# A two-layer kernel: row statistics of the second layer taken in the first layer's steady stage, with a reordered start and last chunk

### Which function is being tuned?

```python
x = x + _L0_attn_ref(_layernorm(x), ...)   # state-space layer
x = x + _L0_ffn_ref(_layernorm(x), ...)    # routed experts and a shared expert

# _L0_attn_ref
zxbcdt = x @ W_in + b_in                    # z, x, B, C, dt
xBC = silu(causal_conv4(xBC) + conv_b)
y = _ssd(x_ssm, dt, a, b_mat, c_mat, D_param, dt_bias)   # chunks of 128, 64 heads of 16
y = y * silu(z)
y = y * rsqrt(mean(y * y) + EPS) * norm_w
return y @ W_out + b_out

# _L0_ffn_ref
topk_idx, topk_w = _gate(x, gate_w, gate_bias)      # 4 of 32 experts
out = _moe(x, topk_idx, topk_w, w1, w2, w3)
shared = silu(x @ shared_gate) * (x @ shared_up) @ shared_down
```

### What was edited?

The statistics of each chunk's output rows are taken on VectorE from the SBUF tile `x2o`, in the pipeline's steps, and kept in `early.mv`. The statistics of the four early tiles and the twelve in the second layer are gone; there GpSimd takes all twelve roots at once and VectorE only normalises. In the start the weight loads are reordered, the transposes of the parameters come behind that of the first tile, ScalarE waits for the head vectors later, the bias of dt is added later and the first step length is computed ahead of the first convolution. The gains of W_out are multiplied in on GpSimd. The last chunk has an order of its own on VectorE: it forms half of quarter 1's differences and adds the skip term; TensorE projects half 1 before half 0, into another bank. The loads of the four early tiles go ahead of that chunk's quarter 1. Routing's order on ScalarE and TensorE changes slightly.

```diff
             load_x(0)
             load_w(DT0, PROJ, wdt_in)
+            load_wx(0)
             load_wx(2)
-            load_wx(0)
+            load_w(B0, DT0, wbc_in)
             load_wz(1)
             load_x(1)
             load_wx(1)
-            load_w(B0, DT0, wbc_in)
             load_wz(0)
...
                 cum_back(s - 1, 0)
+                if s == CHUNKS:
+                    load_early_rows()
                 cum_back(s - 1, 1)
...
-                if here(n) and carried(n):
+                if here(n) and carried(n) and n != LAST:
                     wait(off_ev[h], carries(n))
                     wait(dx_rd, n + 1)
...
             def early_root():
 
-                wait(e_var, 1)
+                wait(next_var, BATCH)
...
+            def norm_gains(half):
+
+                wait(wout_in, 16)
+                wait(vset, 1)
+                for k in range(4 * half, 4 * half + 4):
+                    ins = nc.gpsimd.tensor_tensor(wout[:, k, :], wout[:, k, :],
+                                                  cols[:, 60 + k:61 + k].to_broadcast([P, HID]), ALU.mult)
+                ins.then_inc(params, 1)
...
-                if s == CHUNKS + 1:
+                if s == 0:
+                    norm_gains(0)
+                    norm_gains(1)
+                if s == BATCH + 4:
                     early_root()
...
-            act.wait_ge(heads_in, 16 * 3)
-            nc.scalar.activation(neg_a[:, :], neg_a[:, :], ACT.Exp).then_inc(aset, 1)
             act.wait_ge(consts, 4)
+
+            def decay_rates():
+
+                wait(heads_in, 16 * 3)
+                nc.scalar.activation(neg_a[:, :], neg_a[:, :], ACT.Exp).then_inc(aset, 1)
...
                 take_xnT(s + 1)
+                if s == -1:
+                    decay_rates()
                 tanh_x(s, 0)
                 decays(s - 1, 0)
-                differences(s - 1, 1, 0)
+                if s == CHUNKS:
+                    last_decays()
+                else:
+                    differences(s - 1, 1, 0)
...
-                decays(s - 1, 1)
+                decays(s - 1, 1, PH // 2 if s == CHUNKS else 0)
...
-                square(s - 1, 0)
-                square(s - 1, 1)
+                if s == CHUNKS:
+                    square(s - 1, 1)
+                    square(s - 1, 0)
+                else:
+                    square(s - 1, 0)
+                    square(s - 1, 1)
...
+            def next_stats(n):
+
+                if here(n):
+                    wait(x2_rd, n + 1)
+                    nc.vector.bn_stats(next_stat[:, :], x2o[:, n % 2, :]).then_inc(next_rd, 1)
+                    wait(next_rd, n + 1)
+                    nc.vector.bn_aggr(early.mv[:, n, :], next_stat[:, :]).then_inc(next_var, 1)
...
+            def last_chunk():
+
+                n = LAST
+                last_differences()
+                out_rows(n - 1)
+                silu_z(n, 0)
+                last_masked()
+                next_stats(n - 1)
+                carried_y(n, 1)
+                carried_y(n, 0)
+                last_skip(1)
+                last_skip(0)
+                masked(n, 1, PH // 2)
+                add_diag(n, 1)
+                gate_y(n, 1)
+                add_diag(n, 0)
+                gate_y(n, 0)
...
                 scale_x(s - 1, 0)
+                if s == CHUNKS:
+                    last_chunk()
+                    return
                 out_rows(s - 2)
+                if s == CHUNKS + 1:
+                    next_stats(LAST)
...
                 dt_in(s + 1)
+                if s < CHUNKS:
+                    next_stats(s - 2)
                 carried_y(s - 1, 1)
                 carried_y(s - 1, 0)
+                if s == -1:
+                    steplen(0)
                 convolve_x(s + 1, 0)
...
-                steplen(s + 1)
-                if s == CHUNKS:
-                    early_stats()
+                if s > -1:
+                    steplen(s + 1)
...
-            pe.wait_ge(rows_in, 16 * 6)
-            nc.tensor.transpose(bank[0][:, 0:ROWS], rows[:, :], ident[0:ROWS, 0:ROWS])
-            pe.wait_ge(drow_rd, 1)
-            nc.tensor.transpose(bank[0][:, D0:D0 + KI], drow[:, :], ident[0:KI, 0:KI]).then_inc(cols_ps, 1)
-            pe.wait_ge(vset, 1)
...
+                if s == CHUNKS:
+                    project_out(LAST, 1)
+                    sum_columns(LAST)
+                    project_out(LAST, 0)
+                    return
                 project_out(s - 1, 0)
...
             for s in range(-3, CHUNKS + 4):
                 step(s)
+                if s == -2:
+                    turn_parameters()
...
-            def norm_root(b):
-
-                wide = slice(BATCH * b, BATCH * b + BATCH)
-                on.wait_ge(var_rd, b)
+            def norm_roots():
+
+                rest = slice(BATCH, CHUNKS)
...
+            norm_roots()
...
-            spread_of(1)
             normed(1)
...
-            spread_of(2)
             normed(2)
...
-            spread_of(3)
             gated(3)
             normed(3)
```

More of the change, by code:

```diff
@@ L59 @@
 XNT, DT, BC, CUM, CB, SQ, OUT = 5, 3, 3, 0, 4, 4, 7
+LAST = CHUNKS - 1
+LAST_OUT = 5
 Z, X, XT = (5, 6), (6, 4, 2), (3, 1)
@@ L261, in mamba_stage @@
         mv = sb("mv", [P, 2])
+        next_stat = sb("next_stat", [P, 6])
         carrier = sb("carrier", [P, 1])
@@ L299, in mamba_stage @@
         wdt_in = sem("wdt_in"); wbc_in = sem("wbc_in"); wz_in = sems("wz_in", 2); wx_in = sems("wx_in", XG)
-        wout_in = sem("wout_in"); rows_in = sem("rows_in"); heads_in = sem("heads_in"); bo_in = sem("bo_in"); zero_st = sem("zero_st"); zero_set = sem("zero_set"); early_ld = sem("early_ld")
-        e_stat = sem("e_stat"); e_var = sem("e_var"); e_add = sem("e_add"); e_root = sem("e_root"); e_xn = sem("e_xn")
+        wout_in = sem("wout_in"); rows_in = sem("rows_in"); heads_in = sem("heads_in"); bo_in = sem("bo_in"); zero_st = sem("zero_st"); zero_set = sem("zero_set"); early_ld = sem("early_ld"); early_x = sem("early_x")
+        e_add = sem("e_add"); e_root = sem("e_root"); e_xn = sem("e_xn")
         e_gw = sem("e_gw"); e_gwT = sem("e_gwT"); e_turn = sem("e_turn"); e_xnT = sem("e_xnT"); e_pad = sem("e_pad")
@@ L329, in mamba_stage @@
         rstd2_rd = sem("rstd2_rd"); dx_rd = sem("dx_rd"); yd_rd = sems("yd_rd", 2)
+        last_seg = sem("last_seg"); last_l = sem("last_l"); next_rd = sem("next_rd"); next_var = sem("next_var")
         first_rd = sem("first_rd"); conv_set = sem("conv_set")
@@ L432, in step, with load_early_rows @@
                 clear_rows(s)
-            def load_early():
+            def load_early_rows():
                 wait(xnT_ps, CHUNKS)
-                sp.dma_start(early.xn[0:EXPERTS, :], gate_w).then_inc(early_ld, 16)
                 wait(bc_ps, CHUNKS)
@@ L445, in load_early @@
                     wait(x2_st[c % 2], 16 * (c // 2 + 1))
-                    sp.dma_start(early.x2i()[:, c, :], x2_rows[c, :, :]).then_inc(early_ld, 16)
+                    sp.dma_start(early.x2i()[:, c, :], x2_rows[c, :, :]).then_inc(early_x, 16)
+            def load_early():
+                sp.dma_start(early.xn[0:EXPERTS, :], gate_w).then_inc(early_ld, 16)
                 sp.dma_start(early.gbias(), gate_bias.rearrange("(a n) -> a n", a=1).to_broadcast([P, EXPERTS]))\
@@ L457, in _ @@
             sp.wait_ge(zero_st, 16 * 2 * CHUNKS)
-            sp.wait_ge(early_ld, 16 * 7)
+            sp.wait_ge(early_x, 16 * 4)
+            sp.wait_ge(early_ld, 16 * 3)
         @block.gpsimd
@@ L642, in differences, with decays, last_decays @@
                         ins.then_inc(seg_rd, 1)
-            def decays(n, q):
+            def decays(n, q, first=0):
                 if here(n):
                     wait(seg_rd, segs[n, q])
-                    nc.scalar.activation(L[:, q, :, :], L[:, q, :, :], ACT.Exp, scale=-1.0).then_inc(l_rd[q], 1)
+                    piece = L[:, q, first:PH, :]
+                    nc.scalar.activation(piece, piece, ACT.Exp, scale=-1.0).then_inc(l_rd[q], 1)
+            def last_decays():
+                wait(last_seg, 1)
+                piece = L[:, 1, 0:PH // 2, :]
+                nc.scalar.activation(piece, piece, ACT.Exp).then_inc(last_l, 1)
             def tanh_bc(n):
@@ L825, in silu_bc, with masked @@
                                                    in1=cvbc[:, 1, :], op0=ALU.add, op1=ALU.mult).then_inc(bct_rd, 1)
-            def masked(n, q):
+            def masked(n, q, first=0):
                 if here(n):
@@ L831, in masked, with last_differences, last_masked, last_skip @@
                     wait(cbm_rd, n + 1)
-                    piece = L[:, q, :, :]
-                    nc.vector.tensor_tensor(piece, piece, cbm[:, n % 2:n % 2 + 1, :].to_broadcast([P, PH, P]),
+                    piece = L[:, q, first:PH, :]
+                    nc.vector.tensor_tensor(piece, piece, cbm[:, n % 2:n % 2 + 1, :].to_broadcast([P, PH - first, P]),
```

(97 more changed lines are left out.)

### What did one profiled run look like?

How to read it: one execution, slowest core, us unless ns; L and a number is a source line. 1 busy time by engine, 2 the same in 40 slices (tenths; PEclk the granted TensorE clock), 3 DMA queues, 4 the chain that set the end, 5 groups by cost and what they waited for, 6 DMA issues and landing times. The chain is left out here.

```text
span 1001.7 us, 21618 instructions
## 1 busy us (share of the span) xinstructions
PE 947.4 (95%) x8058; PEld 772.7 (77%) x8058; DVE 725.9 (72%) x1899; ACT 580.1 (58%) x1490; POOL 372.4 (37%) x270
## 2 busy tenths in 40 slices
PE   4998999999999999999999769899999999999994
PEld 4986887788779878877887438677878888888882
DVE  5799999999999999999998656887222222222696
ACT  0598999998999999898999911111012222222000
POOL 2053465336525543663366520666601111111000
PEclk9899999999999999999999869999999999999997
DMA  9646646575675567455747709835289999963895
GB/s 310 249 162 184 208 153 203 202 232 174 203 224 177 203 206 224 157 179 221 235 141 231 244 11 355 315 115 192 71 301 349 361 340 364 355 213 142 303 358 190
DMA packets 91700, 226.75 MB, mean 226 GB/s; under 512 B 12739, under 2 KB 29199, under 8 KB 81099
## 3 DMA queue, kind: packets, MB, share of 16 engines
q1 hardware_dynamic: 83056, 211.66, 63.0%
q0 software_dynamic: 7680, 13.31, 3.5%
q10 hardware_dynamic: 858, 0.40, 0.1%
HBM read 174.81 MB, written 62.65 MB: 237 GB/s over the span
## 5 line engine op out<-in xcount | busy, mean ns | idle before, releaser
L638 ACT ACTIVATE L<-L,cum_s 128x128 f32<-128x128 f32 x1024 | 310.3, 393 | 14.8 <-DMA L<-cum_rows 14.8
L1139 PE MATMUL bank<-xnT,win 128*128 128x131 f32 (+1 forms) x2304 | 281.5, 280 | 0.0
L1139 PEld LDWEIGHTS bank<-xnT,win 128*128 128x128 f32 x2304 | 269.9, 194 | 8.9 <-issue 8.9
L536 POOL TENSOR_TENSOR L<-L,cbm 128x2048 f32<-128x2048 f32 x32 | 145.7, 4556 | 4.0 <-ACT L L648 3.9
L1272 PE MATMUL bank<-wout,y 128*128 128x512 f32 x256 | 120.4, 615 | 5.4 <-DVE y L951 5.4
L648 ACT ACTIVATE L<-L 128x2048 f32<-128x2048 f32 x64 | 121.8, 1903 | 0.0
L799 DVE SCALAR_TENSOR_TENSOR cvx<-bank,hw,cvx 128x128 f32<-128x128 f32 x384 | 112.5, 345 | 4.5
L1958 DVE SCALAR_TENSOR_TENSOR tg<-tg,bank 128x256 f32<-128x256 f32 x32 | 13.5, 422 | 136.5 <-ACT tg L1731 136.5
L513 POOL TENSOR_TENSOR dx<-cvx,cols 128x1024 f32<-128x1024 f32 x16 | 33.7, 2109 | 190.7 <-DVE cvx L890 190.7
L1653 POOL DMA_INDIRECT made_rows<-win,dest x32 | 31.1, 972 | 175.3 <-ACT win L1726 170.2
L1272 PEld LDWEIGHTS bank<-wout,y 128*128 128x128 f32 x256 | 48.7, 197 | 61.4 <-issue 53.2
(11 more groups left out here) (255 smaller groups left out, 1524.2 us busy)
## 6 DMA issues: line engine op xcount, KB each, us to landing
L<-cum_rows SPq DMA_DIRECT2D x64, 1024.0 KB, 5.6
made_rows<-zeros SPq DMA_DIRECT2D x16, 1024.0 KB, 6.3
w1s<-in_L_ffn_w SPq DMA_DIRECT2D x32, 512.0 KB, 4.7
w3s<-in_L_ffn_w SPq DMA_DIRECT2D x32, 512.0 KB, 6.5
w2s<-in_L_ffn_w SPq DMA_DIRECT2D x32, 512.0 KB, 7.4
w1s<-made_rows SPq DMA_DIRECT2D x16, 1024.0 KB, 8.5
slot_rows<-zeros SPq DMA_DIRECT2D x16, 520.0 KB, 7.2
win<-slot_rows SPq DMA_DIRECT2D x32, 260.0 KB, 5.6
```

The costliest lines, as they stand in the source:

```text
L536: nc.gpsimd.tensor_tensor(piece, piece, cbm[:, n % 2:n % 2 + 1, :].to_broadcast([P, PH, P]), ALU.mult).then_inc(m_rd[q], 1)
L638: ins = nc.scalar.activation(row, row, ACT.Relu, scale=-1.0, bias=cum_s[:, n % 2, q * PH + h:q * PH + h + 1])
L1139: ins = nc.tensor.matmul(into[:, t * wide:(t + 1) * wide], win[:, k, c0 + t * P:c0 + (t + 1) * P], xnT[:, n % 2, k, HALO - halo:HALO + P], ...
```

### What were the times without the change?

| | us |
|---|---|
| median of three runs | 1002.37 (1000.65 to 1002.87) |
| the profiled execution's own time | 1003.4 |
| its span in the trace | 1001.7 |
| TensorE busy | 947.4 (95%) |
| VectorE busy | 725.9 (72%) |
| ScalarE busy | 580.1 (58%) |
| GpSimd busy | 372.4 (37%) |

### What did the forecast say?

TensorE was taken to set the pace of the first layer's steady stage, with VectorE's slack barely holding the statistics. The terms summed as 1002.4 + 4 - 4 - 2 - 11 - 4 = 985.4 us; predicted 985 us, between 975 and 995.

### What happened to the run time?

Faster: a run takes 1.1% less time than it did.

The changed kernel takes 990.16 us (median of four runs, 984.58 to 993.44) against 1001.51 us for the kernel before (median of four runs too), a ratio of 0.9887 (95% interval 0.9853 to 0.992): 11.35 us faster. The span of its profiled execution is 989.2 us against 1001.7 us, 12.5 us less.

The account below looks back on a forecast made before the run.

Parts of the forecast that it names:

- The last chunk: End of the first layer: without statistics, with work split and half 1 projected early, last rows come about 11 us earlier.
- The steady stage: First layer, fourteen chunks: new statistics on VectorE mostly fit its slack; 4 us of 13 us fall on the path.
- the slack of 1.4 us a chunk: Steady stage: VectorE idle for 2.06 us of 50, about 1.4 us in a chunk of some 33 us.
- The gains of W_out: First layer: eight tiles, 4.4 us, leave VectorE; 2 us of that should show as time saved.
- The start: Start of the kernel: waits for parameters and three small vectors go, first projection about 4 us earlier; 4 us saved.
- The first projection: Start of the kernel: only the parameter transposes, done at about 9.5 us, stay ahead; it starts about 4 us earlier.
- The second layer: Routing stage: loses twelve statistics, 10 us of VectorE work; 4 us counted as saved, since TensorE has its own work.

### Why the total held although its terms did not

The main cause of the outcome: the change gains 11.35 us because the start of the program and its one-time work got shorter by 9.4 us (the mean square of the first chunk comes at 84.31 us and not at 93.74 us) and the last chunk by 4.3 us. The twelve statistics moved out of the second layer bring no gain: the steady stage gets 7.0 us longer and the second layer 5.8 us shorter, and with twelve of the sixteen statistics put back in the second layer the kernel took 988.92 us against 990.16 and 989.81 us for the changed one, ratios whose intervals overlap. The stages are read from the traces; no run put back the start or the gains of W_out as a whole.

- **The last chunk, forecast 11 us, gave 4.3 us.** This is the step that failed: "With the statistics gone, the quarter split between ScalarE and VectorE, the skip off GpSimd and half 1 projected while half 0 is finished, the last rows should come about 11 us earlier." It counted the work of each engine, and not that the work given to VectorE runs beside two GpSimd masks of 9.07 us. Eight differences of 0.34 us each took 9.67 us, and TensorE stood still for 6.36 us. Two of the eight waited:

```profile
564.87 3.60 DVE L884 SCALAR_TENSOR_TENSOR L<-L,cum_s,zeros 128x128 f32<-128x128 f32 x1
...
568.39 4.58 DVE L884 SCALAR_TENSOR_TENSOR L<-L,cum_s,zeros 128x128 f32<-128x128 f32 x1
```

  The first ends at 568.47 us, in the middle of GpSimd's stretch from 563.76 to 572.83 us, where one mask follows the other; the second at 572.97 us, behind the last. With the zeros read from PSUM the same eight took 2.16 us beside the masks; with the masks cut to one head each and the zeros in SBUF they took 2.18 us, the end of the first layer came 7.1 us sooner after chunk 14's mean square, and the time was 982.22 us against 989.81 us on the same chip. The 4.3 us gained and these 7.1 us make 11.4 us: without this wait the term would have been about as forecast. The masks' own results were not what was waited for: TensorE's waits in the last chunk of the changed kernel name VectorE, not GpSimd. The Trainium skill, page SBUF — State Buffer, section SBUF: two separate sides, states that a VectorE operation with two SBUF inputs and a GpSimd operation that reads SBUF use a shared port that one of them holds for its whole instruction; the 3.60 and 4.58 us here, and their fall to 2.16 us for all eight with one input in PSUM, agree with it.
- **The steady stage, forecast to lose 4 us, lost 7.0 us.** That TensorE set the pace before was right, and so was the size of the statistics, 0.95 us a chunk. The forecast counted on some 9 us of the slack of 1.4 us a chunk, and only 7.0 us of it were filled. From the mean square of chunk 0 to that of chunk 13 VectorE was idle for 19.7 us (442.3 less 422.6 busy). Of this it waited 9.4 us for other engines; 10.3 us were gaps between its own instructions. Its waits in a stretch of 450 us of the kernel before:

```profile
DVE cvx L796 <- PE bank L1139: 7.0, 12, 1.0
DVE x2o L988 <- PE bank L1272: 3.8, 6, 1.4
DVE y L941 <- PE bank L1227: 0.2, 1, 0.2
DVE vpe L979 <- PE bank L1297: 0.2, 1, 0.2
```

  That is 11.2 us, under 0.9 us a chunk. After the change VectorE's waits for TensorE from chunk 0 to chunk 13 fell from 9.4 to 2.0 us, the gaps stayed (10.7 us), and TensorE began to wait for VectorE. VectorE's busy time there rose by 14.0 us, to 436.6 us, and not all of it was statistics (11.3 us): the clamp of the step lengths rose from 8.6 to 12.3 us, and it waits beside GpSimd's masks, as the last section shows. With twelve statistics put back, eight of the nine later chunks were shorter again, mostly by 0.8 us.
- **The gains of W_out, forecast 2 us, gave 4.8 us.** Moving them to GpSimd took their whole length off the path. The kernel before has them between two VectorE steps with nothing to wait for:

```profile
79.98 0.42 DVE L890 SCALAR_TENSOR_TENSOR cvx<-thx,cvx 128x256 f32<-128x256 f32 x1
80.32 4.89 DVE L1022 TENSOR_SCALAR wout<-wout,cols 128x512 f32<-128x512 f32 x8
85.13 0.68 DVE L951 TENSOR_TENSOR y<-y,sz 128x512 f32<-128x512 f32 x1
```

  In the changed kernel the first and the third follow each other (75.37 and 75.70 us): its lead over the kernel before goes from 4.61 to 9.43 us across them, and at the mean square of chunk 0 it is still 9.43 us.
- **The start, forecast 4 us, gave 4.6 us, but the reason fits only in part.** The first projection, forecast to start about 4 us earlier, did start 3.5 us earlier (13.44 to 9.91 us). What ScalarE waited for, however, was the return of the cumulative sums from DRAM: its first row of L started 4.32 us earlier, and putting the first step length behind the convolution again, which held TensorE up by 2.18 us, moved neither that row (33.20 against 33.19 us) nor the time (987.62 us). The sums were ready 7.4 us earlier (20.36 and not 27.79 us), but were asked for only 1.6 us earlier (28.35 and not 29.92 us), when the load of W_out had landed; the answer then took 4.8 us and not 7.6 us. So that the start gave what was forecast was in part luck: what the queue of loads kept back, no term of the sum had counted.
- **The second layer, forecast 4 us for twelve statistics less on VectorE, gave 5.8 us, of which 4.0 us are theirs.** From the barrier to the first matmul of the experts the kernel before took 135.5 us (601.7 to 737.2), the changed kernel 131.5 us (594.98 to 726.5), and all five profiles without these statistics took 131.4 to 131.6 us; with the twelve statistics put back it was 136.2 us. So this term was right. The other 1.8 us lie between the start of the experts' last matmul with `w3s` and the end, in a part that the diff does not touch: 82.9 us before, 81.1 us after, and 78.6 to 79.9 us in the other five profiles. No edit accounts for them, and the profiles after the change differ there by 2.5 us among themselves.

The sum of the terms was 17 us and the traces show 12.5 us: the errors of +6.7 and +3.0 us at the end and in the steady stage were partly offset by 2.8, 1.8 and 0.6 us that the other terms gave above their forecast. That the total fell so near to the forecast is luck.

### What carries over to other kernels?

When work goes from one engine to VectorE, look at what GpSimd does in that stretch: here an operation with two inputs in SBUF waited for the whole of a GpSimd mask (4.58 us for 0.34 us of work), and curing it handed the wait to the next one (5.55 us for 1.21 us). Idle time in a busy share is not all room: here 19.7 us were idle, 9.4 us of them waits for other engines, and 7.0 us could be filled. So count the waits. One-time work in the middle of a saturated stream counted in full here (4.8 us for eight multiplications), so look for it before moving work that repeats.

### What did the runs show of the hardware that was not expected?

- Between two GpSimd masks that followed each other at once, VectorE got one waiting operation done and then waited for the whole second mask (3.60 us, then 4.58 us, then six more in 1.6 us).
- An operation with one SBUF input waited as well. In the changed kernel a clamp of 128x64, with input and output in SBUF, took 1.61 us beside a GpSimd mask and ended within 0.05 us of it (62.48 and 62.43 us); at 13.60 us, with GpSimd idle, it took 0.19 us:

```profile
57.88 4.55 POOL L546 TENSOR_TENSOR L<-L,cbm 128x2048 f32<-128x2048 f32 x1
...
60.87 1.61 DVE L814 TENSOR_SCALAR dtm<-dtm 128x64 f32<-128x64 f32 x1
```

  The same section of the Trainium skill's page SBUF — State Buffer names VectorE's two-port modes as a second case; this row would fit it, and no run here isolates it. It is no single case: in the changed kernel this clamp took over 1 us in eleven chunks, each time ending 0.05 or 0.06 us behind a mask, and 0.19 or 0.20 us where no mask ran.
- One chunk of the kernel before, and one of the kernel with twelve statistics put back, took 36.4 us where its neighbours took 33 to 34 us, at the full granted clock. In the changed kernel's first profile no chunk did, in its second one took 36.8 us among some of 35 us. This stays unexplained; in the first pair of profiles, of the kernel before and the changed one, it makes the loss of the steady stage about 2 us smaller than the ordinary chunks alone would.
